# The low parts of the weighted expert rows, made by GpSimd instead of VectorE for the first 33 chunks

### What is the reference?

```python
x = x + tanh(g_xattn[0]) * wkv(w, u, layernorm(x), ctx)
x = x + tanh(g_ffn[0]) * ffn(layernorm(x), ...)
x = x + tanh(g_xattn[1]) * cross_attention(layernorm(x), ctx, ...)
x = x + tanh(g_ffn[1]) * experts(layernorm(x), ...)

# experts: W holds the softmax weights of each token's top 8 experts, 0 elsewhere
gu = einsum('nh,eih->nei', x, gu_w)
gate, up = gu[..., :I], gu[..., I:]
inter_w = silu(gate) * up * W[:, :, None]
out = einsum('nei,ehi->nh', inter_w, dp_w)
# the shared expert, weighted by a sigmoid, is added
```

### Which lines change?

A program for GpSimd makes the low parts of chunks 0 to 32 with the same subtraction. VectorE skips them, and waits once, ahead of chunk 33's low part, until the 33 are done, so that the count keeps its order. All other waits stay.

```diff
             def experts_low(d):
+                if d <= SHARED:
+                    return
+                if d == SHARED + 1:
+                    dve.wait_ge(inL_ready, d)
                 if d >= 2:
                     dve.wait_ge(edown_done, d - 1)
...
+        @block.gpsimd
+        def _(pool):
+            for d in range(SHARED + 1):
+                pool.wait_ge(inH_ready, d + 1)
+                if d >= 2:
+                    pool.wait_ge(edown_done, d - 1)
+                nc.gpsimd.tensor_tensor(inL[:, d % 2, :], inter[:, d % 2, :], inH[:, d % 2, :],
+                                        ALU.subtract).then_inc(inL_ready, 1)
```

### What did one profiled run look like?

One profiled execution on the slowest core, in us unless ns is written; L12 is line 12 of the kernel. 1 busy time (PEld: TensorE's weight loads), 2 busy tenths in 40 slices (PEclk: granted clock), 3 DMA queues, 4 the chain that ended last, 5 costly groups with the idle time before them and its releaser, 6 DMA issues.

```text
span 471.3 us, 7717 instructions
## 1 busy us (share of the span) xinstructions
PE 400.7 (85%) x2609; PEld 194.6 (41%) x2612; DVE 362.6 (77%) x813; ACT 304.1 (65%) x441; POOL 0.2 (0%) x4
## 2 busy tenths in 40 slices
PE   1024758888756899999999999999999999999996
PEld 1011345434432344456643343355444444444443
DVE  5899796855789999799998576689456777777754
ACT  4899876899738645777698788736334444444422
POOL 0000000000000000000000000000000000000000
PEclk9997797899957699999999999999999999999998
DMA  8503214200000345434231654110324555554201
GB/s 289 237 1 112 67 44 125 68 1 1 3 1 33 112 135 168 134 114 124 78 113 57 210 137 125 56 57 2 120 95 147 170 168 171 170 162 130 67 24 45
DMA packets 31778, 47.99 MB, mean 102 GB/s; under 512 B 5626, under 2 KB 15226, under 8 KB 31228
## 3 DMA queue, kind: packets, MB, share of 16 engines
q1 hardware_dynamic: 31740, 47.51, 31.8%
HBM read 46.18 MB, written 1.31 MB: 101 GB/s over the span
## 4 chain that ended last, share of the span: by engine, by line
PE 74%; DVE 16%; issue 5%; ACT 4%; DMA 1%; SPq 0%; DVEq 0%; ACTq 0%
PE ps L1899 37%; PE ps L2235 17%; PE ps L2012 6%; PE ps L2000 3%; PE ps L1890 2%; PE ps L1943 2%; PE ps L2022 2%; PE ps L1924 1%; PE ps L1979 1%; DMA regC<-in_ctxT_dram 1%; PE ps L1988 1%; DVE regF L1394 1%; DVE tiny L1373 1%; DVE bn L1133 1%; ACT regF L799 1%
## 5 line engine op out<-in xcount | busy, mean ns | idle before, releaser
L1899 PE MATMUL ps<-hH,regW 128*128 128x512 f16 x248 | 84.1, 395 | 6.3 <-ACT regW L1024 3.6
L1024 ACT ACTIVATE regW<-ps 128x512 f32<-128x512 f32 x52 | 31.0, 597 | 85.9 <-PE ps L1899 83.7
L1899 PE MATMUL ps<-hH,regC 128*128 128x512 f16 x264 | 85.5, 379 | 0.0
L1797 DVE TENSOR_TENSOR regW<-ps,regW 128x512 f32<-128x512 f32 x64 | 44.1, 689 | 44.0 <-PE ps L1899 43.6
L1899 PE MATMUL ps<-hL,regC 128*128 128x512 f16 x132 | 50.0, 379 | 0.0
L1899 PE MATMUL ps<-hL,regW 128*128 128x512 f16 x124 | 49.0, 395 | 0.0
L2235 PE MATMUL ps<-regW,regC 128*128 128x512 f16 x198 | 48.2, 379 | 0.5 <-DVE regW L1780 0.5
L1037 ACT CAST regW<-regW 128x512 f16<-128x512 f32 x64 | 39.2, 612 | 9.7 <-DVE regW L1824 5.2
L2235 PE MATMUL ps<-regW 128*128 128x512 f16 x180 | 45.1, 388 | 0.2 <-DVE regW L1780 0.2
L1780 DVE TENSOR_TENSOR regW<-regW 128x512 f16<-128x512 f32 x64 | 43.7, 683 | 1.1 <-ACT regW L1037 1.1
L1899 PEld LDWEIGHTS ps<-hH,regW 128*128 128x128 f16 x248 | 25.0, 101 | 40.9 <-issue 6.6
(11 more groups left out here) (249 smaller groups left out, 699.9 us busy)
## 6 DMA issues: line engine op xcount, KB each, us to landing
regW<-routing_dram SPq DMA_DIRECT2D x130, 128.0 KB, 2.9
regP<-in_gu_dram SPq DMA_DIRECT2D x36, 256.0 KB, 2.9
fw<-in_gu_dram SPq DMA_DIRECT2D x20, 256.0 KB, 3.0
regP<-in_dp_dram SPq DMA_DIRECT2D x36, 128.0 KB, 3.0
regO<-in_ffn_dram SPq DMA_DIRECT2D x3, 1024.0 KB, 9.3
fw<-in_dp_dram SPq DMA_DIRECT2D x20, 128.0 KB, 3.1
x<-in_x_dram SPq DMA_DIRECT2D x2, 512.0 KB, 8.3
regC<-in_ctxT_dram SPq DMA_DIRECT2D x1, 1024.0 KB, 5.3
```

What stands on the lines that cost most here:

```text
L1024: nc.scalar.activation(sgm[:, c % 2, :], bank(gate_bank(c)), ACT.Silu, scale=UNSCALE).then_inc(esilu_done, 1)
L1797: V.tensor_tensor(rows, bank(gate_bank(c) + 1), rows, ALU.mult).then_inc(et_done, 1)
L1899: mm = T.matmul(out_ap, w(k), a(k), start=(n == 0), stop=(n == 3 * DK - 1))
```

### How fast was the old version?

| | |
|---|---|
| median of 3 runs | 474.47 us (474.26 to 477.09) |
| profiled execution | 473.05 us, span 471.3 us |
| TensorE busy | 400.7 us (85%) |
| VectorE busy | 362.6 us (77%) |
| ScalarE busy | 304.1 us (65%) |
| GpSimd busy | 0.2 us |
| low parts on VectorE (line 1780) | 64 of 128 x 512, 683 ns each, 43.7 us |
| chain that ended last | TensorE 74%, VectorE 16%, ScalarE 4% |

### What happened to the run time?

Change in run time: +0.52%.

Over 20 runs of each, the kernel took 476.97 us (475.0 to 478.47) after the change and 474.16 us (472.59 to 477.09) before: ratio 1.0052, 95% interval 1.0036 to 1.0068. It is slower by half a per cent, some 2.5 us by the ratio. The profiled execution after has a span of 475.9 us.

A forecast was written before the change was run, and what follows sets the result against it. TensorE was taken to bound the kernel where the change acts, so 20 us off VectorE would gain about 0, at most 1 us, with GpSimd's latency hidden: 475.0 us, range 472.3 to 482.0, with 6.4 us of blocking as a risk.

The forecast's parts named there:

- Where the change acts, TensorE sets the time: From 161.70 us on, matmuls lie end to end; the 20 us taken off VectorE are not on the path, gain about 0.
- The gain of 0 to 1 us at the start: At the start, where VectorE still led, taking subtractions off it gains at most 1 us.
- GpSimd's latency hides: Second chunk, high part's end to output product: GpSimd has 2.4 us, over three times VectorE's 0.68, so its latency hides.
- The way to slower: Two-tile SBUF reads block: VectorE loses 0.76 us per chunk in ten before 195 us, 6.4 reaches TensorE: 481 us; over 1% slower: 0.28.

The follow-up runs named there:

- 66 fills: Kernel before, plus two GpSimd fills of 128 x 1024 f32 for each of the first 33 chunks, for which nothing waits: 475.82 us, ratio 1.0031.

### Why the prediction held, and which of its steps missed

The time forecast was 475.0 us, within 1% of before, in a range of 472.3 to 482.0. Measured were 476.97 us, 0.5% more than before. That it fell within 1% is in part luck: one cost was put at nothing and came to some 0.9 us, and another, left as a risk of 6.4 us, came at some 1.3 us. Together they stayed small.

**The main cause.** GpSimd and VectorE hold each other up when GpSimd reads SBUF and VectorE reads two tiles there, and some of VectorE's delay ends at TensorE. With the change but with GpSimd filling tiles in place of subtracting, equally late and reading nothing, the kernel took 474.89 us against 474.73 before (ratio 1.0005); with the subtractions the ratio is 1.0052. In the trace, VectorE's untouched instructions take 10.8 us more with the subtractions and 3.0 us more with the fills. With two subtractions for each of the 33 chunks added to the kernel before, for which nobody waits, it took 501.36 us.

**Where the change acts, TensorE sets the time: right.** VectorE was freed of 33 subtractions and no time was gained. With the fills, which leave all of VectorE's instructions 19.6 us shorter in sum than before, the kernel still took 474.89 us.

**The gain of 0 to 1 us at the start: none is seen.** The stretch in which the first low parts are made takes 46.18 us against 45.22 before, and 45.74 in a second trace, of the kernel with only the last two low parts back on VectorE.

**GpSimd's latency hides: this step missed in part.** GpSimd was expected to have 2.4 us for a low part. Free of VectorE it needs 1.16 us, which fits. Held by VectorE it took 1.37 to 2.24 us in seven of the first eight, and TensorE waited 0.42 us for the second one. That wait isn't in the trace of the kernel with only the last two back on VectorE, where TensorE's granted clock ahead of it was lower (0.67 of full speed on the mean of ten us, against 0.83), so it is no fixed cost. And the step looked at one place only. At chunks 31 and 32 VectorE waits 5.9 us for the routing table's DMA (here after the change):

```profile
341.30 0.69 DVE L1828 TENSOR_TENSOR regW<-regW 128x512 f32<-128x512 f32 x1 [5.86 <-DMA regW<-routing_dram]
```

Behind it the chain from weighting over high and low part to output product lies bare: VectorE's low part cost TensorE 0.48 us there, GpSimd's cost 1.24. With the low parts of these two chunks back on VectorE this stretch took 23.05 us instead of 23.86, 22.92 before. So 0.8 to 0.9 us of the loss that the traces show come from here.

**The way to slower: the mechanism was right, its size was not.** The prediction took a full stop of VectorE for each of the ten subtractions before 195 us, and 6.4 us at TensorE. Where the stop is complete it is about 0.95 us (1.64 against 0.69, 2.17 against 1.22), but it is seldom complete: 0.33 us on the average of the 33, less than the 0.61 us by which each subtraction taken away relieves VectorE. So VectorE's program got shorter as a whole, and what cost time were single stops ahead of a product that TensorE waited for. What reached TensorE was 0.5 to 0.6 us in that stretch and 0.78 us in the 129 us behind it, where no loss had been foreseen.

**Which pairs hold each other up.** The weighting, with two inputs in SBUF, takes 755 ns on average with GpSimd's subtractions and 686 with its fills; the up product, with one input in PSUM, stays at 689 and 690. The Trainium skill (SBUF — State Buffer, "Who interferes with whom") says that a VectorE instruction with two SBUF inputs contends with a GpSimd instruction that reads SBUF, and not with one that only writes; the traces agree. A `tensor_scalar` of 4 columns, with one tensor input in SBUF, took 1.13 us instead of 0.17 beside a subtraction, and another took 0.88 beside a fill. The same section of the Trainium skill says that a `tensor_scalar` can, if its operands meet certain conditions, use both ports and then contends with GpSimd; the traces agree. A subtraction of 512 columns, free of VectorE, took GpSimd 1.16 us. By the Trainium skill (GPSIMD Engine Reference, section 3.1, "Elementwise — side-by-side cycle accounting"), with 2.6 cycles an element at 1.2 GHz, it would be an estimated 1.11 us.

**What stays open.** The split of the loss into some 1.3 us of hold and 0.9 us of latency rests on one trace of each kernel, and another 0.4 us that these traces differ by arose ahead of GpSimd's first subtraction. The timed runs show the hold clearly and don't resolve the latency.

### What carries over to other kernels?

Before work is moved from VectorE to GpSimd, count the VectorE instructions around it that read two SBUF tiles: beside a GpSimd subtraction, which reads SBUF too, the one that came second waited for the other. Here a subtraction takes GpSimd 1.16 us and VectorE 0.68, and moving 33 of them gave back 10.8 of the 22.6 us that it freed. VectorE's products with one input in PSUM ran beside GpSimd unchanged. And latency that hides on average doesn't hide at the place where the chain starts anew behind a DMA: there the later low part cost TensorE 0.76 us more of waiting.

### What was unexpected of the hardware?

The hold doesn't depend on the held instruction's size: a VectorE step on 4 columns took 1.12 us instead of 0.16 because a GpSimd subtraction was under way, 0.96 us more, and a step on 1024 columns took 2.17 instead of 1.22, 0.95 more. GpSimd is held as well: its subtraction ran from 1.16 us, free, to 2.24 us, and 43.6 us in all where 33 x 1.16 = 38.3 were needed. And GpSimd's fills, which read nothing, still held six `tensor_scalar` steps of VectorE with 2 to 256 columns, by 3.2 us in all when 66 fills ran.
